# Selective-scan block with FFN on 8 cores: broadcasts of delta and C as four loads each, wider transposes, new orders of work

**Profiler page.** The page is one execution under the profiler, slowest core; times in us unless marked ns, Lnnn a source line. Parts: engine busy times, 40 slices in busy tenths (PEclk is TensorE's granted clock), DMA queues, the critical chain, the costliest instruction groups (busy, mean ns, idle before and its releaser), DMA issues.

```text
span 198.1 us, 7754 instructions; the slowest of 8 cores (191.8 to 198.1 us)
## 1 busy us (share of the span) xinstructions
PE 150.8 (76%) x3390; PEld 117.6 (59%) x3390; DVE 134.1 (68%) x217; ACT 115.9 (59%) x264; POOL 97.3 (49%) x83
## 2 busy tenths in 40 slices
PE   7769349867788598810089972939999999999991
PEld 7547237646466376400056752727658888999991
DVE  2897953999898395800198899997899794461005
ACT  2127417989697089300499999509999530483150
POOL 6013820749998648830084665947595542210002
PEclk9999966999999789985559997585999999999998
DMA  3740862222215222222210000000000000000001
GB/s 66 156 123 22 323 199 100 103 103 109 89 45 158 102 102 108 110 105 106 105 41 3 3 3 0 3 3 0 7 2 3 5 3 0 0 3 26 0 0 30
DMA packets 7257, 12.25 MB, mean 62 GB/s; under 512 B 1384, under 2 KB 4784, under 8 KB 7224
## 3 DMA queue, kind: packets, MB, share of 16 engines
q1 hardware_dynamic: 7224, 11.76, 17.5%
HBM read 10.25 MB, written 1.25 MB: 58 GB/s over the span
## 4 chain that ended last, share of the span: by engine, by line
PE 46%; DVE 18%; issue 15%; DMA 14%; SPq 4%; ACT 1%; DVEq 0%; ACTq 0%
PE bank L1033 11%; PE dbu L897 8%; DMA delta_rows<-delta 7%; DVE prod L837 6%; DMA c_rows<-x_dbl 5%; PE y L916 5%; PE bank L1026 4%; DVE u L738 3%; DVE normed L686 3%; PE dbu L1033 3%; PE bank L1047 3%; PE bank L875 2%; SPq L385 2%; PE y L910 2%; DMA delta_rep<-delta_rows 2%
## 5 line engine op out<-in xcount | busy, mean ns | idle before, releaser
L514 POOL TENSOR_TENSOR prod<-prod,c_rep 128x1024 f32<-128x1024 f32 (+1 forms) x39 | 75.5, 1949 | 33.3 <-DVE prod L837 17.9
L837 DVE TENSOR_TENSOR_SCAN prod<-decays,dbu 128x1024 f32<-128x1024 f32 (+1 forms) x32 | 63.2, 2007 | 30.1 <-ACT decays L630 15.6
L897 PE MATMUL dbu<-b_on_diagonals,du_t 64*32 64x128 f32 x2048 | 43.5, 301 | 24.9 <-DVE prod L837 22.6
L630 ACT ACTIVATE decays<-delta_rep,a_rep 128x255 f32<-128x255 f32 (+2 forms) x152 | 56.4, 454 | 9.9 <-issue 9.7
L897 PEld LDWEIGHTS dbu<-b_on_diagonals,du_t 64*32 64x32 f32 x2048 | 32.4, 116 | 37.0 <-DVE prod L837 27.4
L538 ACT ACT_TABLE_LOAD x22 | 28.2, 1283 | 1.1 <-PEq L1095 0.7
L444 POOL TENSOR_TENSOR rstd<-var_eps,minus_half 128x1 f32<-128x1 f32 (+1 forms) x14 | 8.5, 608 | 35.4 <-DVE var_eps L679 35.3
L916 PE MATMUL y<-prod,fold 128*32 128x256 f32 (+1 forms) x320 | 17.4, 357 | 0.0
L993 PE MATMUL bank<-ident,du 128*32 128x128 f32 x256 | 10.5, 302 | 8.0 <-issue 7.5
L993 PEld LDWEIGHTS bank<-ident,du 128*32 128x32 f32 x256 | 7.8, 120 | 10.6 <-issue 9.6
L916 PEld LDWEIGHTS y<-prod,fold 128*32 128x32 f32 x320 | 11.0, 119 | 4.7 <-issue 0.9
(11 more groups left out here) (110 smaller groups left out, 205.9 us busy)
## 6 DMA issues: line engine op xcount, KB each, us to landing
delta_rep<-delta_rows SPq DMA_DIRECT2D x7, 512.0 KB
h_t<-in_h_t_dram SPq DMA_DIRECT2D x4, 512.0 KB, 14.2
c_rep<-c_rows SPq DMA_DIRECT2D x4, 512.0 KB
delta_rows<-delta SPq DMA_DIRECT2D x7, 128.0 KB
w_t<-in_w_t_dram SPq DMA_DIRECT2D x3, 256.0 KB, 10.8
x_tok<-in_x_dram SPq DMA_DIRECT2D x2, 128.0 KB, 3.1
in_t<-in_in_t_dram SPq DMA_DIRECT2D x2, 128.0 KB, 3.9
z_t<-in_in_t_dram SPq DMA_DIRECT2D x1, 256.0 KB, 5.4
```

Of the source, the lines that this page charges most:

```text
L514: nc.gpsimd.tensor_tensor(state(u), state(u), CR[:, s, d, :, l:l + n], ALU.mult).then_inc(pool_prod_ready, 1)
L630: i_ = act_fn(DA[:, u % NDA, pitch * k + 1:pitch * k + 1 + hi - lo], delta_, ACT.Exp, scale=AR[:, NR * q + r, k:k + 1])
L837: nc.vector.tensor_tensor_scan(h_, a_, b_, 0.0, ALU.mult, ALU.add).then_inc(scan_done, 1)
L897: i_ = mm(o, DUT[rows, q, g, DW * r:DW * (r + 1)], DG[rows, d, g, j:NS // 2:NJ, :], start=True, stop=True)
```

**Timings so far.**

| what | before |
|---|---|
| time, median of 3 | 199.45 us |
| the profiled execution's own time | 199.92 us |
| its span, slowest core | 198.1 us (cores 191.8 to 198.1) |
| busy: TensorE, its weight load, VectorE, ScalarE, GpSimd | 150.8, 117.6, 134.1, 115.9, 97.3 us |
| mean granted clock of the eight cores | 0.893 to 0.913 |
| the hardware_dynamic queue | 7224 packets, 11.76 MB, 17.5% of 16 engines |
| last four broadcasts of delta issued | 73.89 to 82.97 us |

**Reference program.**

```python
def _mamba(x, ...):                       # twice, the second on the flipped sequence
    xi, z = jnp.split(x @ in_w.T, 2, axis=-1)                  # 256 inner channels each
    u = silu(causal_conv(xi, conv_w, 4 taps) + conv_b)
    x_dbl = u @ xproj_w.T
    dt, Bm, Cm = x_dbl[..., :8], x_dbl[..., 8:24], x_dbl[..., 24:]
    delta = softplus(dt @ dt_w.T + dt_b)
    dA = jnp.exp(jnp.einsum('bld,dn->bldn', delta, -jnp.exp(Alog)))
    dBu = jnp.einsum('bld,bln,bld->bldn', delta, Bm, u)
    h = a * h + b;  y = jnp.einsum('bdn,bn->bd', h, c)         # scan over the tokens, 16 states
    return (y + u * Dp) * silu(z) @ out_w.T

x = x + layernorm(layernorm(concat(mamba_fw(n) + n, flip(mamba_bw(flip(n)) + flip(n))) @ proj_w.T + proj_b) * ln_w + ln_b)
    # n = layernorm(x)
h = silu(x1 @ w1.T * w1_s) * (x1 @ w2.T * w2_s)                # x1 = layernorm(x), 512 hidden
h = gelu(h @ h1.T * h1_s); h = gelu(h @ h2.T * h2_s)
x = x + layernorm(h @ w3.T * w3_s)
```

**Change tried.** Each broadcast of delta and of C, one transfer with an outer dimension of four with stride zero, becomes four transfers, one for each group of 32 partitions, and the waits count four. The transposes of delta*u and of B take 64 rows for one matmul in place of 32, and the product with the diagonal of D is one matmul of 128 columns in place of four; that is 158 matmuls fewer. The orders of all engines are new (their beginnings are shown, and SyncE's in full), and product 35 goes from GpSimd to VectorE.

```diff
@@ -52,55 +52,55 @@
-ON_DVE = (39,)
+ON_DVE = (35, 39)
...
-    "pe": steps("f0:xT taps f0:in0 f0:in1 f0:in2 f0:in3 f0:z0 f0:z1 we f0:xd0 f0:dt0 f0:bt1 f0:xd1 f0:dt1 f1:xT f0:bt0 "
-                 "f0:dt2 f0:dt3 f1:in2 f1:in3 f0:dut0 f0:rep_delta dbu0 dbu1 f1:in1 f1:in0 f0:dut2 f0:dut1 dbu2 dbu3 f1:xd1 "
-                 "f1:xd0 dbu4 dbu5 f1:dt1 f1:dt0 f1:dt2 dbu6 f1:bt0 dbu7 f1:dt3 sums0 dbu8 dbu9 f0:dut3 sums1 dbu10 f1:dut0 "
-                 "dbu11 f1:dut1 dbu12 f0:z2 f0:z3 f1:bt1 dbu13 f1:dut2 dbu14 dbu15 sums2 dbu16 dbu17 f1:z2 f1:z3 dbu18 dbu19 "
...
-    "act": steps("f0:xT f0:silu_u0 f0:silu_z0 f0:silu_u1 f0:xd0 f0:silu_u2 f0:silu_z1 f0:silu_u3 tables_softplus f0:sp0 "
-                 "f0:bt1 f0:xd1 f0:sp1 f1:xT f0:sp3 f0:sp2 tables_exp a_exp f0:dut0 decay0 decay1 decay2 decay3 tables_silu "
-                 "f1:silu_u3 f1:silu_u2 f1:silu_u0 f0:dut1 f0:dut2 f1:silu_u1 tables_exp decay4 f1:xd1 f1:xd0 decay5 decay6 "
-                 "decay7 tables_softplus f1:sp3 f1:sp1 f1:sp0 f1:sp2 tables_exp decay8 decay9 decay10 f0:dut3 decay11 "
-                 "decay12 f1:dut0 decay13 f1:dut1 decay14 tables_silu f0:silu_z2 f0:silu_z3 tables_exp decay15 decay16 "
...
-    "dve": steps("f0:stats f0:aggr f0:var f0:norm fold d_diag tap_cols f0:conv0 f0:conv1 f0:conv2 f0:conv3 f1:stats p12 "
-                 "f1:aggr f1:var f1:norm f0:du0 we f0:diag0 f1:conv3 a_neg f1:conv2 scan0 scan1 f1:conv0 f1:conv1 scan2 "
-                 "scan3 scan4 scan5 scan6 scan7 f1:diag0 gate0 scan8 scan9 gate1 scan10 scan11 scan12 scan13 scan14 scan15 "
-                 "scan16 gate2 scan17 scan18 scan19 f1:diag1 gate3 scan20 scan21 b0:stats_a b0:aggr_a b0:var_a scan22 scan23 "
-                 "b0:centre b0:affine b0:stats_b b0:aggr_b gate4 b0:var_b scan24 b0:norm_b scan25 b0:res_b scan26 b0:stats_c "
...
-    "sp": steps("affine ffn1 ffn2 ffn3 ffn0 c00 ffn5 rep_direct dstore01 cl00 dstore02 rep01 dstore03 c01 rep02 cl01 c11 "
-                 "c10 cl11 rep03 dstore11 ffn4 dstore12 dstore10 cl10 dstore13 rep12 rep11 rep10 rep13 out0 out2 out1"),
+    "pe": steps("f0:xT taps f0:in1 f0:in0 f0:in3 f0:in2 f0:bt0 f0:xd0 we f0:dt1 f0:xd1 f0:dt0 f1:xT f0:dt3 f1:in2 f1:in3 "
+                 "f0:dt2 f0:dut0 f1:in0 f1:in1 f0:rep_delta f0:dut1 dbu0 dbu1 f0:z0 f0:z1 f0:z3 dbu2 f0:z2 dbu3 dbu4 f0:bt1 "
+                 "f0:dut2 f1:xd1 dbu5 f1:xd0 f0:dut3 dbu6 f1:dt0 f1:dt3 dbu7 sums0 dbu8 dbu9 f1:dt1 dbu10 sums1 dbu11 dbu12 "
+                 "f1:dt2 dbu13 f1:bt0 dbu14 f1:dut0 sums2 dbu15 f1:dut1 f1:z1 dbu16 f1:bt1 f1:z0 dbu17 dbu18 f1:z3 dbu19 "
...
+    "act": steps("tables_exp f0:xT a_exp tables_silu f0:silu_u1 f0:silu_u0 f0:silu_u3 f0:xd0 f0:bt0 f0:silu_u2 "
+                 "tables_softplus f0:sp1 f0:xd1 f0:sp0 f1:xT f0:sp2 f0:sp3 tables_silu f1:silu_u2 tables_exp f0:dut0 decay0 "
+                 "decay1 f0:dut1 decay2 decay3 tables_silu f0:silu_z3 f0:silu_z2 f0:silu_z1 f1:silu_u1 f1:silu_u3 f0:silu_z0 "
+                 "f1:silu_u0 tables_exp decay4 f0:dut2 decay5 f1:xd1 f1:xd0 decay6 f0:dut3 decay7 decay8 decay9 decay10 "
+                 "decay11 decay12 tables_softplus f1:sp0 f1:sp3 f1:sp2 f1:sp1 tables_exp decay13 decay14 f1:dut0 decay15 "
+                 "decay16 f1:dut1 decay17 decay18 tables_silu f1:silu_z1 f1:silu_z0 tables_exp decay19 decay20 decay21 "
...
+    "dve": steps("f0:stats f0:aggr f0:var f0:norm tap_cols fold f0:conv1 f0:conv0 f0:conv3 f0:conv2 f1:stats f1:aggr f1:var "
+                 "f1:norm d_diag we f0:du1 p12 f1:conv2 f1:conv3 a_neg f1:conv0 f1:conv1 scan0 scan1 scan2 scan3 f0:diag1 "
+                 "scan4 scan5 scan6 scan7 gate0 scan8 scan9 scan10 gate1 scan11 scan12 f1:diag0 scan13 scan14 scan15 scan16 "
+                 "gate2 scan17 scan18 f1:diag1 gate3 f1:du2 scan19 scan20 b0:stats_a b0:aggr_a b0:var_a scan21 scan22 "
+                 "b0:centre gate4 b0:affine b0:stats_b b0:aggr_b b0:var_b scan23 b0:norm_b b0:res_b b0:stats_c b0:aggr_c "
...
+    "sp": steps("c00 ffn5 dstore01 ffn1 cl00 ffn4 ffn0 rep_direct c01 dstore03 ffn3 cl01 affine dstore02 ffn2 rep01 rep02 "
+                 "rep03 c10 c11 cl10 dstore10 dstore12 dstore13 rep10 rep13 dstore11 rep11 rep12 cl11 out0 out1 out2"),
...
@@ -342,7 +342,7 @@
             elif u < NR:
                 eng.wait_ge(rep_first[u - NEAR], 16 * NJ)
             else:
-                eng.wait_ge(rep_in[s][q], 16)
+                eng.wait_ge(rep_in[s][q], 16 * NJ)
 
         def counts(engine, step):
             return TAKEN[engine, stream(step)]
@@ -361,8 +361,9 @@
             def c_load(s, d):
 
                 sp.wait_ge(c_out[s][d], 16)
-                rows = c_dram[s, d].rearrange("(a j) m l -> j a (m l)", a=1).to_broadcast([NJ, DW, NK * L])
-                sp.dma_start(CR[:, s, d, :, :].rearrange("p m l -> p (m l)"), rows).then_inc(c_in[s][d], 16)
+                for j in range(NJ):
+                    rows = c_dram[s, d, j:j + 1].rearrange("a m l -> a (m l)").to_broadcast([DW, NK * L])
+                    sp.dma_start(CR[DW * j:DW * (j + 1), s, d, :, :].rearrange("p m l -> p (m l)"), rows).then_inc(c_in[s][d], 16)
 
             def delta_store(s, q):
 
@@ -381,8 +382,8 @@
             def rep_load(s, q):
 
                 sp.wait_ge(delta_out[s][q], 16)
-                rows = delta_dram[s, q].rearrange("(a c) r l -> a c (r l)", a=1).to_broadcast([NJ, DW, NR * L])
-                sp.dma_start(REP[:, s, q, :, :].rearrange("p r l -> p (r l)"), rows).then_inc(rep_in[s][q], 16)
+                for j in range(NJ):
+                    sp.dma_start(REP[DW * j:DW * (j + 1), s, q, :, :], delta_dram[s, q]).then_inc(rep_in[s][q], 16)
 
             load(XT[:, 0, :, :], x_seq[0], x_in[0])
             load(n_in[:, 0, :], w["in_t"][:, 0, 0:DI], w_in[0])
@@ -505,7 +506,7 @@
 
                 s, q, d, r, l, n = unit(u)
                 if u == first_of(s, d):
-                    pool.wait_ge(c_in[s][d], 16)
+                    pool.wait_ge(c_in[s][d], 16 * NJ)
                 pool.wait_ge(scan_done, u + 1)
                 if goes_on(u):
 
@@ -839,7 +840,7 @@
             def product(u):
 
                 s, q, d, r, l, n = unit(u)
-                dve.wait_ge(c_in[s][d], 16)
+                dve.wait_ge(c_in[s][d], 16 * NJ)
                 dve.wait_ge(scan_done, u + 1)
                 nc.vector.tensor_tensor(state(u), state(u), CR[:, s, d, :, l:l + n], ALU.mult).then_inc(prod_ready, 1)
 
@@ -905,9 +906,7 @@
                     pe.wait_ge(gated, i)
                 done(pe, "act", f"f{s}:silu_u{q}")
                 done(pe, "dve", "fold", "d_diag")
-                for r in range(NR):
-                    c = slice(DW * r, DW * (r + 1))
-                    mm(Y[c, 0, 0:n], DD[:, q, c], U[:, s, q, l:l + n], start=True, stop=False)
+                mm(Y[:, 0, 0:n], DD[:, q, :], U[:, s, q, l:l + n], start=True, stop=False)
                 if products_before(NR * (i + 1), False):
                     pe.wait_ge(prod_ready, products_before(NR * (i + 1), False))
                 pe.wait_ge(pool_prod_ready, products_before(NR * (i + 1), True))
@@ -979,18 +978,18 @@
                     done(pe, "act", *(f"{st}:silu_u{DT * n + t}" for t in range(DT)))
                     for g in range(NG):
                         for t in range(DT):
-                            for i in range(128 // DW):
-                                b = RANK + NS // 2 * (DW * i // GT)
-                                i_ = mm(o[DW * i:DW * (i + 1), NS // 2 * g:NS // 2 * (g + 1)],
-                                        U[:, s, DT * n + t, GT * g + DW * i % GT:][:, 0:DW], xpT[:, DT * n + t, b:b + NS // 2],
+                            for h in range(2):
+                                b = RANK + NS // 2 * h
+                                i_ = mm(o[GT * h:GT * (h + 1), NS // 2 * g:NS // 2 * (g + 1)],
+                                        U[:, s, DT * n + t, GT * g:GT * (g + 1)], xpT[:, DT * n + t, b:b + NS // 2],
                                         start=(t == 0), stop=(t == DT - 1))
                 elif kind == "dut":
 
                     done(pe, "dve" if f"{st}:du{n}" in ORDER["dve"] else "pool", f"{st}:du{n}")
                     pe.wait_ge(const_ok, 3)
                     for g in range(NG):
-                        for i in range(128 // DW):
-                            i_ = mm(o[DW * i:DW * (i + 1), 128 * g:128 * (g + 1)], DU[:, n, GT * g + DW * i % GT:][:, 0:DW],
+                        for h in range(2):
+                            i_ = mm(o[GT * h:GT * (h + 1), 128 * g:128 * (g + 1)], DU[:, n, GT * g:GT * (g + 1)],
                                     ident[:, :], start=True, stop=True)
                 elif kind == "in":
                     d, t = n // DT, n % DT
```

More of the change, by code:

```diff
@@ L54 @@
 ALL_UNITS = NR * len(TILES)
-ON_DVE = (39,)
+ON_DVE = (35, 39)
 BACKS = ((0, (0, 1)), (1, (0,)), (1, (1,)))
 ORDER = {
-    "pe": steps("f0:xT taps f0:in0 f0:in1 f0:in2 f0:in3 f0:z0 f0:z1 we f0:xd0 f0:dt0 f0:bt1 f0:xd1 f0:dt1 f1:xT f0:bt0 "
[9 rows of a table removed]
```

(11 more changed lines are left out.)

**Forecast.** The scan phase, losing most to waits for broadcasts, was taken to set the order up to about 150 us, TensorE to bound the last 48 us. Sum: 199.45 - 14 - 4 - 1 + 1 = 181.5 us; predicted 181, range 174 to 188.

**After the run.** Change in run time: -8.8%.

| | before | after |
|---|---|---|
| time, median | 199.39 us (197.87 to 200.56, 4 runs) | 181.12 us (180.18 to 182.85, 4 runs) |
| ratio, 95% interval | | 0.9117 [0.9017, 0.9216] |
| span of the profiled core | 198.1 us | 181.0 us |
| busy: TensorE, VectorE, ScalarE, GpSimd | 150.8, 134.1, 115.9, 97.3 us | 152.1, 131.0, 115.4, 95.1 us |
| broadcasts of delta, 512 KB each | 7 loads | 28 loads of 128 KB |

What follows compares the result with a forecast made beforehand.

Steps and rivals of the forecast that it cites:

- The hole before unit 16: Scan, 81 to 97 us: VectorE's 14.8 us wait is three broadcasts queued at 107 GB/s; 14 us gained.
- The rate of the split loads: Broadcasts split over 32 partitions use all DMA engines: about 411 GB/s, so 1.3 us for 512 KB.
- 4 us from earlier C and shorter waits in the early scan: GpSimd's 10.4 us wait for the first C broadcast, with VectorE's waits for dbu: only 4 us counted as gain.
- its way to the other side: Split loads and later softplus queue behind large weight loads, unit 16 and early decays starve; near 200 us (within 2% 0.03, slower 0.02).
- the last 48 us: End of the kernel: bound by TensorE, busy 22.0 of 22 us from 150 to 172, keeps its length.
- 158 matmuls fewer: On TensorE: little gain, since narrow matmuls overlap on separate columns; 1 us counted.
- One more product on VectorE: On VectorE: one added product costs about 1 us.

**Why the prediction was right, and where its steps were not.**

**The main cause: the broadcasts of delta, which ScalarE's decays and so VectorE's scans wait for, had used four of sixteen DMA engines.** With the split of each broadcast alone, in the old orders and with the old matmuls, the kernel took 184.61 us, ratio 0.9175 [0.9077, 0.9274] to before; the whole change has 0.9117 [0.9017, 0.9216], so what its other parts added together is not clear of the noise. The reverse agrees: with the new orders and matmuls and whole broadcasts it took 198.95 us, 0.9914. The prediction held that the 15 us in which all engines stood still before unit 16 were three transfers in a row at 107 GB/s, with 26% of the DMA engines, because each began with a dimension of four. That was right. In that stretch 4.1 pieces of 4 KB were in flight at a time. The share was 0.96 once each load began with 32 rows, and stayed at 0.27, with a time of 202.32 us, when the four loads were cut so that each still began with four. It is the shape and not the number of loads; one single load with another outermost dimension was not run.

**The hole before unit 16 (the scan goes through 40 units), forecast at 14 us gained: right.** VectorE's wait of 14.8 us there went to none in every run with the broadcasts split by rows. With the needed transfer put first and nothing else changed it went to 4.6 us, about one transfer, and the kernel took 192.05 us. Either remedy works on this hole; the split does without the order. The prediction took the hole for transfer time because three transfers (14.7 us) are as long as the wait (14.8 us). That match is partly luck, since it needs VectorE to run dry (at 83.25 us) about when the first of the three began (about 82 us, counted back from the decays at 96.67 us); the run with the needed one first is the proof.

**The rate of the split loads, estimated at 411 GB/s: wrong by a factor of two.** The step scaled 107 GB/s by the DMA share, 107/0.26. Measured were 209 GB/s at a share of 0.96, so 512 KB take 2.5 us and not 1.3. Four engines moved about 26 GB/s each (107/(0.26 x 16)); sixteen moved 14 each (209/(0.96 x 16)). The hole closed all the same, because even at 2.5 us a broadcast delta was there before VectorE came to unit 16, so this miss cost the sum nothing there.

**4 us from earlier C and shorter waits in the early scan: wrong, 1.3 us were lost on the slowest core (1.5 us gained on the median core).** Two steps failed. First, the wait of GpSimd for C (10.4 us) did go, but VectorE, which sets the pace there, was not held by it: with the split alone this wait was gone too, and units 0 to 15 ended at 83.0 us against 83.25 before (medians 81.2 and 82.2 us). In the kernel before, too, VectorE's waits in that part are for ScalarE and TensorE and none for GpSimd. Second, the prediction counted as if nothing else would move up. In the new order of the queue the broadcast that unit 4 needs stood behind two weight loads of 512 KB, one load of C, three stores and the rows of the affine norm; ScalarE stood 10.6 us before unit 4, and VectorE waited 6.4 us of them. When that broadcast alone was moved ahead of these, the kernel took 175.31 us, ratio 0.8689 [0.8577, 0.8801], and unit 16 came 7.9 us sooner. The prediction named such starving behind weight loads as its way to the other side, for the whole gain; it came about in part.

**The rest, from unit 16 on: partly not forecast, it got 3.5 us shorter.** Only of the last 48 us did the prediction say that they keep their length. From unit 16 to the end the span fell from 100.0 to 96.5 us on the slowest core. The medians of the eight cores tell from what: 99.2 us before, 98.9 with the split alone, 96.0 with the split and the new orders but the old narrow matmuls, 96.3 in the kernel after. So it came with the new orders (with product 35 on VectorE among them), not with the wide matmuls; which step of the orders did it is not shown. The granted clock does not explain it: in the 10 us behind the start of unit 16 it was 0.67 before and 1.00 both with the split alone and in the kernel after, and with the split alone this part was hardly shorter. The last part, from the end of unit 39's scan, is TensorE's and did not shorten, as forecast: 36.3 us before (161.8 to 198.1) and 37.6 us after (143.4 to 181.0).

**158 matmuls fewer, forecast at 1 us: not told apart from nothing.** With them put back the ratio was 0.9134 [0.9052, 0.9216] against 0.9117, and the three groups kept TensorE busy 20.4 us narrow and 21.6 us wide. The trace bears out that narrow ones overlap: 256 records of 312 ns each, 80 us in all, took 10.8 us of TensorE. But the wide ones overlap too (128 of 297 ns in 9.6 us), and that separate columns are the reason is not shown.

**One more product on VectorE, forecast at 1 us lost: too much.** The product of unit 35 took 0.69 us there. It was not run by itself.

So the cause and the size of the hole were right, but that the total came out within a us of the forecast is luck: two misses cancel. The early scan gave 5.3 us less than expected (4 expected, 1.3 lost), against 3.5 us of shortening behind unit 16 that was not expected and a hole that gave 14.8 us in place of 14.

**What to carry to other kernels.**

Read the DMA share beside the GB/s: a stretch in which everything waits for loads at a share of a quarter is not at the limit of its DMA engines, and the first thing to look at is the outermost dimension of the transfer. A broadcast over groups of partitions should begin with many rows; here that was done with one load a group. More loads of the same outer shape gained nothing here. And after such a repair list for each unit what stands ahead of its load in the queue: a single step moved forward was worth a further 4 points of the ratio here (0.9117 to 0.8689).

**What the runs showed of the hardware that was not expected.**

- Four times the DMA engines gave twice the rate. With the split alone the broadcasts ran at 209 GB/s with a share of 0.96, while the other cores ran the same program. In the kernel after, the stretch from 43 to 46 us, in which the queue held a store, a weight load of 512 KB and the start of a broadcast, moved 308 GB/s at 0.99:

```profile
40.00:43.00 3.00, 2.15 (x34) 1.77 (x36) 0.00 (x0) 0.00 (x0) 2.23 (x1) 0.50 1.03 25
43.00:46.00 3.00, 3.00 (x24) 2.54 (x23) 2.29 (x1) 0.00 (x0) 0.00 (x0) 0.50 0.99 308
46.00:50.00 4.00, 3.13 (x71) 1.90 (x69) 0.00 (x0) 0.00 (x0) 0.00 (x0) 0.91 0.89 209
```

  A full share therefore says little of the rate; the first of these rows has full engines and 25 GB/s. Of its 162 pieces 144 have 512 bytes, and the only loads of such pieces in the queue then are the rows of the affine norm, three loads of 64 KB, each one row repeated for 128 partitions. All 384 of them went from 37.2 to 44.1 us, ahead of unit 4's broadcast; a weight load of 512 KB at 308 GB/s would take 1.7 us. In the run with unit 4's broadcast moved ahead of them the same pieces went in 2.3 us (37.8 to 40.1 us), so they are not always this slow; the cause was not tried. The Trainium skill, "HBM Reference", section "Specifications (TRN2)", puts a core's part at about 358 GB/s when both cores of a pair stream; the stretch with the weight load comes near it, the broadcasts do not. Why was not tried. One difference is that a weight load writes all 128 partitions and each split load only 32; a broadcast that begins with many rows and writes 128 partitions in one load was not run.
- The granted clock was low in and after the holes. It was 0.71 in the 16 us of the old hole, in which TensorE was busy 3.53 us, and 0.50 (1.2 GHz) from 40 to 46 us in the new one, after TensorE had been busy only 1.30 of the 4 us before.
